# A decoder layer in fp32r pairs: V of all head groups made ahead of the passes

## What was changed

V of all groups is made before pass 0. A tile of 128 tokens of x is stationary and four groups' weights (512 columns) move through it, so a product comes out as tokens by features and needs no turn: 32 products, 16 tiles by 2 sets of four groups. ScalarE copies each to SBUF and stores it to a tensor in device memory; each pass loads its 64 x 1024 block twice, one copy per half of the partitions, and splits it from SBUF. The last four products are placed within pass 0. In a pass the turn of the probabilities comes after the second projection instead of the fourth, the first mix before the last projection, and one output product before the scores; the scores' second half alone waits for the last rotation. In the last phase the product with the signs waits for `u_low` only after its four products of `u_high`.

```diff
+        v_all = nc.dram_tensor("v_all", (G, CHUNKS, T, PAIRS, 2, D), F32, kind="Internal").ap()
+        wv_high = (w_high[:, :, 0:VGROUPS * D], wo_high[:, :, :])
+        wv_low = (w_low[:, :, 0:VGROUPS * D], wo_low[:, :, :])
+        v_out = v_raw[:, 1, :, :, :].rearrange("p r b d -> p (r b d)").rearrange("p (s c) -> p s c", s=2)
...
+            def load_v(n):
...
+                if n >= 2:
+                    sp.wait_ge(v_low_done, n - 1)
...
+                for half in range(2):
+                    sp.dma_start(v_raw[half * T:(half + 1) * T, n % 2, :, :, :], v_all[g, c])\
+                        .then_inc(v_raw_loaded[n % 2], 16)
...
+            def values_high(i):
+                q, t = v_tile(i)
+                if i < TILES:
+                    pe.wait_ge(x_low_done, t + 1)
+                if i == 0 or i == TILES:
+                    pe.wait_ge(wv_high_done, (q + 1) * VGROUPS)
+                if i >= 2:
+                    pe.wait_ge(v_copied, i - 1)
+                tok = slice(t * P, (t + 1) * P)
+                for k in range(KT):
+                    mm(ps[:, bank_v(i), :], x_high[:, k, tok], wv_high[q][:, k, :], start=(k == 0), stop=False)
+                    mm(ps[:, bank_v(i), :], x_low[:, k, tok], wv_high[q][:, k, :], start=False, stop=False)
...
+            def values_rest(i):
+                q, t = v_tile(i)
+                if i == 0 or i == TILES:
+                    pe.wait_ge(wv_low_done, (q + 1) * VGROUPS)
+                for k in range(KT):
+                    last = mm(ps[:, bank_v(i), :], x_high[:, k, t * P:(t + 1) * P], wv_low[q][:, k, :], start=False,
+                              stop=(k == KT - 1))
+                last.then_inc(v_product, 1)
...
             def score(n, first):
-                pe.wait_ge(rotated, ROPE_TILES * (n + 1))
                 if not first:
                     pe.wait_ge(masked, 2 * n)
...
-                for h in range(2):
-                    for r in range(2 * h, 2 * h + 2):
-                        for j in range(2):
+                for j in range(2):
+                    pe.wait_ge(rotated, ROPE_TILES * n + 2 * j + 3)
+                    for h in range(2):
+                        for r in range(2 * h, 2 * h + 2):
...
+            values_high(0)
+            values_high(1)
+            turn_x(2)
+            values_rest(0)
+            values_rest(1)
+            turn_x(3)
+            for i in range(2, V_PRODUCTS - V_LATE):
+                values(i)
+                if i + 2 < TILES:
+                    turn_x(i + 2)
...
                     project(j, c)
-                    if j == (REP - 1 if n > 1 else REP) and not first:
+                    if j == 1 and not first:
                         attention_a(m)
-                pe.wait_ge(cos_done, ROPE_TILES * n + REP)
-                if c == 0:
-                    pe.wait_ge(w_low_done, PROJ_TILES * (g + 1))
-                project(REP + 1, c)
-                if not first:
-                    attention_b(m)
-                pe.wait_ge(cos_done, ROPE_TILES * n + ROPE_TILES)
-                pe.wait_ge(v_copied, n + 1)
+                    if j == REP - 1 and not first:
+                        if n == 1:
+                            pe.wait_ge(v_copied, V_PRODUCTS)
+                        else:
+                            pe.wait_ge(resid_added, 4 * m)
+                        mix(m, 0)
                 if first:
-                    pe.wait_ge(x_low_done, TILES)
-                for r in range(PAIRS):
-                    last = nc.tensor.transpose(ps[:, bank_values(n), r * P:(r + 1) * P],
-                                               v_turn[:, r * P:(r + 1) * P], ident)
-                last.then_inc(v_turned, 1)
-                score(n, first)
-                if not first:
...
-                    for r in range(PAIRS):
+                    for r in range(1, PAIRS):
+                        mix(m, r)
+                    out_project(m, 0)
+                score(n, first)
+                if first:
+                    for i in range(V_PRODUCTS - 2, V_PRODUCTS):
+                        values(i)
+                if not first:
+                    for r in range(1, PAIRS):
                         out_project(m, r)
...
             def sign_product(t):
-                pe.wait_ge(u_low_done, t + 1)
+
+                pe.wait_ge(u_high_done, t + 1)
...
+                act.wait_ge(v_raw_loaded[n % 2], 32 * (n // 2 + 1))
+                copy(v_high[:, :, :, :], v_raw[:, n % 2, :, :, :]).then_inc(v_high_done, 1)
```

More of the change, by code:

```diff
@@ L46 @@
 GCOLS = (REP + 2) * D
+KQCOLS = (REP + 1) * D
+VGROUPS = C // D
 XH, LH = 8, 64
@@ L120, in decoder_layer @@
         pt = sb(one, "pt", [P, PAIRS, 2, 2 * P], F32R)
-        v_turn = sb(one, "v_turn", [P, CHUNK])
+        v_raw = sb(one, "v_raw", [P, 2, PAIRS, 2, D])
         v_high = sb(one, "v_high", [P, PAIRS, 2, D], F32R)
@@ L175, in decoder_layer @@
         x_loaded = {c: sem(f"x_loaded{c}") for c in range(1, CHUNKS)}
-        x_tile_loaded, x_rest_loaded = sem("x_tile_loaded"), sem("x_rest_loaded")
+        x_tile_loaded, x_rest_loaded = [sem("x_tile_loaded0"), sem("x_tile_loaded1")], sem("x_rest_loaded")
         const_loaded, bo_loaded = sem("const_loaded"), sem("bo_loaded")
-        wk_loaded, wqkv_loaded, wo_loaded = sem("wk_loaded"), sem("wqkv_loaded"), sem("wo_loaded")
+        wv_loaded = [sem(f"wv_loaded{i}") for i in range(VGROUPS)]
+        wqkv_loaded, wo_loaded = sem("wqkv_loaded"), sem("wo_loaded")
+        wv_high_done, wv_low_done = sem("wv_high_done"), sem("wv_low_done")
+        v_product, v_copied = sem("v_product"), sem("v_copied")
+        v_stored = [sem("v_stored0"), sem("v_stored1")]
+        v_raw_loaded = [sem("v_raw_loaded0"), sem("v_raw_loaded1")]
         tables_copied, tables_set = sem("tables_copied"), sem("tables_set")
         x_turned, x_high_done, x_low_done = sem("x_turned"), sem("x_high_done"), sem("x_low_done")
-        zeroed, biased = sem("zeroed"), sem("biased")
+        biased = sem("biased")
         w_high_done, w_low_done = sem("w_high_done"), sem("w_low_done")
@@ L270, in _, with load_wv @@
         def _(sp):
+            def load_wv(q):
+                for i in range(VGROUPS):
+                    sp.dma_start(stage[:, :, i * D:(i + 1) * D], wqkv[q * VGROUPS + i, :, :, KQCOLS:GCOLS])\
+                        .then_inc(wv_loaded[i], 16)
             sp.dma_start(const[:, :], consts).then_inc(const_loaded, 16)
[L272 to L275, removed]
+            load_piece(sp, slice(0, 1), 0, x_tile_loaded[0])
+            load_wv(0)
+            load_piece(sp, slice(1, 2), 0, x_tile_loaded[1])
+            for k in range(3):
+                load_piece(sp, slice(2, PAIRS), k, x_rest_loaded)
             for c in range(1, CHUNKS):
@@ L279, in _ @@
                                  xt[at, c * PAIRS:(c + 1) * PAIRS, :]).then_inc(x_loaded[c], 16)
[L280 removed]
+            def load_v(n):
+                if n >= 2:
+                    sp.wait_ge(v_low_done, n - 1)
+                g, c = n // CHUNKS, n % CHUNKS
+                if n == 0:
+                    for stored_half in v_stored:
+                        sp.wait_ge(stored_half, 16 * TILES)
+                if n == 1:
+                    for stored_half in v_stored:
+                        sp.wait_ge(stored_half, 16 * V_PRODUCTS)
+                for half in range(2):
+                    sp.dma_start(v_raw[half * T:(half + 1) * T, n % 2, :, :, :], v_all[g, c])\
+                        .then_inc(v_raw_loaded[n % 2], 16)
             def load_wo(g):
[L283 removed]
+                sp.wait_ge(w_low_done, ROPE_TILES * (g + 1))
                 sp.dma_start(stage_wo, wo[g]).then_inc(wo_loaded, 16)
             def load_wqkv(g):
[L287 to L289 removed]
+                if g:
+                    sp.wait_ge(wo_low_done, g)
+                    sp.wait_ge(wo_low_rest_done, g)
+                else:
+                    sp.wait_ge(wv_low_done, 2 * VGROUPS)
+                sp.dma_start(stage[:, :, :], wqkv[g, :, :, 0:KQCOLS]).then_inc(wqkv_loaded, 16)
+            sp.wait_ge(wv_low_done, VGROUPS)
+            load_wv(1)
+            sp.dma_start(bo_row, attn_bo.partition_broadcast(P)).then_inc(bo_loaded, 16)
+            load_wqkv(0)
+            load_v(0)
             load_wo(0)
+            load_v(1)
             load_wqkv(1)
+            load_v(2)
+            load_v(3)
+            load_v(4)
             for k, bias in enumerate((x_bq, x_bk)):
@@ L317, in _ @@
                 load_wqkv(g)
+                for n in range((g - 1) * CHUNKS + 2, g * CHUNKS + 1):
+                    load_v(n)
                 load_wo(g)
+                load_v(g * CHUNKS + 1)
+            load_v(ALL - 2)
+            load_v(ALL - 1)
             ct = ctx.rearrange("(i p) c -> i p c", p=P)
@@ L366, in idle_products, with turn_x @@
                     mm(ps[:, BANK_XS, :], sign_w[:, 0, 0:P], sign_w[:, 0, :], start=True, stop=True)
[L368 to L384, removed]
```

(231 more changed lines are left out.)

57 lines of the change are left out of this document (27 added, 30 removed).

## The program it belongs to

```python
# 32 sequences of T=64 tokens, C=512; H=32 query heads, G=8 groups of keys and values, D=128
q = (x @ Wq).reshape(B, T, H, D).transpose(0, 2, 1, 3)
k = (x @ Wk).reshape(B, T, G, D).transpose(0, 2, 1, 3)
v = (x @ Wv).reshape(B, T, G, D).transpose(0, 2, 1, 3)
q, k = _apply_rope(q, cos, sin), _apply_rope(k, cos, sin)
scores = where(causal, einsum('bgrtd,bgsd->bgrts', q by group, k) * D ** -0.5, -inf)
out = einsum('bgrts,bgsd->bgrtd', softmax(scores), v)
x = _layernorm(x + out by token @ Wo + bo)
x = _layernorm(x + _L0_xattn_ref(x, ctx, ctx, ...))   # attention over channels, 8 heads
x = _layernorm(x + _L0_ffn_ref(x, ...))               # routed scales around sign(weight)
```

## The kernel as it stood

| What | before |
|---|---|
| time, median of 3 runs | 1211.68 us |
| the profiled execution: its time, its span | 1214.51 us, 1212.6 us |
| TensorE busy, of the span | 1179.3 us (97%) |
| VectorE, ScalarE, GpSimd busy | 828.0, 573.6, 643.1 us |
| the chain that ended last: TensorE, VectorE, issue | 84%, 8%, 4% |
| DMA moved, mean over the span | 37.47 MB, 31 GB/s |
| granted TensorE clock, mean | 0.998 of full speed |

### One profiled run, no edit

How to read it: one execution, slowest core, us unless ns; L and a number is a source line. 1 busy time by engine, 2 the same in 40 slices (tenths; PEclk the granted TensorE clock), 3 DMA queues, 4 the chain that set the end, 5 groups by cost and what they waited for, 6 DMA issues and landing times.

```text
span 1212.6 us, 28995 instructions
## 1 busy us (share of the span) xinstructions
PE 1179.3 (97%) x12031; PEld 987.5 (81%) x12031; DVE 828.0 (68%) x1397; ACT 573.6 (47%) x1010; POOL 643.1 (53%) x610
## 2 busy tenths in 40 slices
PE   7999999999999999999999999999999999899996
PEld 5788888888888888888888888888888888777774
DVE  5756776676657565766566666756575666999994
ACT  4544444444444444444444444444444444546774
POOL 4755763364546454464336444645455543238886
PEclk9999999999999999999999999999999999999999
DMA  9100101000100110011001010001001000202212
GB/s 238 57 1 1 36 16 42 1 31 6 54 1 1 36 53 1 1 36 53 1 1 36 1 53 2 17 20 54 1 1 36 1 1 2 84 28 56 71 48 54
DMA packets 13699, 37.47 MB, mean 31 GB/s; under 512 B 3536, under 2 KB 4176, under 8 KB 11648
## 3 DMA queue, kind: packets, MB, share of 16 engines
q1 hardware_dynamic: 13248, 35.09, 9.3%
q10 hardware_dynamic: 320, 0.52, 0.2%
HBM read 31.41 MB, written 4.19 MB: 29 GB/s over the span
## 4 chain that ended last, share of the span: by engine, by line
PE 84%; DVE 8%; issue 4%; POOL 2%; DMA 1%; ACT 0%; SPq 0%; DVEq 0%; POOLq 0%; ACTq 0%
PE ps L392 14%; PE ps L394 14%; PE ps L393 14%; PE ps L425 10%; PE ps L427 9%; PE ps L426 9%; PE ps L448 4%; PE ps L415 2%; PE ps L416 2%; PE ps L402 2%; PE ps L497 1%; DMA resid<-in_x 1%; DVE x_sum L1159 1%; DVE xsum L1169 1%; DVE xsum L1210 1%
## 5 line engine op out<-in xcount | busy, mean ns | idle before, releaser
L1431 POOL TENSOR_TENSOR swapped<-swapped,tables 128x512 f32<-128x512 f32 x160 | 206.7, 1292 | 350.6 <-ACT swapped L739 346.6
L739 ACT ACTIVATE swapped<-ps 64x512 f32<-64x512 f32 x320 | 189.8, 593 | 381.4 <-PE ps L394 378.8
L392 PE MATMUL ps<-x_high,w_high 128*128 128x512 f32 x768 | 302.2, 393 | 1.8 <-DVE by_cos L1016 1.4
L394 PE MATMUL ps<-x_high,w_low 128*128 128x512 f32 x768 | 299.1, 389 | 0.0
L393 PE MATMUL ps<-x_low,w_high 128*128 128x512 f32 x768 | 299.0, 389 | 0.0
L1016 DVE TENSOR_TENSOR by_cos<-ps,tables 128x512 f32<-128x512 f32 x160 | 110.8, 692 | 250.3 <-ACT swapped L739 182.9
L425 PE MATMUL ps<-wo_high,o_high 128*128 128x512 f32 x512 | 203.3, 397 | 0.6 <-DVE o_low L958 0.6
L427 PE MATMUL ps<-wo_high,o_low 128*128 128x512 f32 x512 | 199.5, 390 | 0.0
L426 PE MATMUL ps<-wo_low,o_high 128*128 128x512 f32 x512 | 199.4, 389 | 0.0
L1439 POOL TENSOR_TENSOR q_rot<-by_cos,swapped 128x512 f32<-128x512 f32 x128 | 166.6, 1301 | 14.4 <-DVE by_cos L1016 5.2
L392 PEld LDWEIGHTS ps<-x_high,w_high 128*128 128x128 f32 x768 | 144.2, 188 | 31.6 <-DVE by_cos L1016 2.0
(11 more groups left out here) (122 smaller groups left out, 1735.4 us busy)
## 6 DMA issues: line engine op xcount, KB each, us to landing
stage<-in_wqkv SPq DMA_DIRECT2D x7, 1536.0 KB, 6.2
stage<-in_wo SPq DMA_DIRECT2D x8, 1024.0 KB, 4.8
ctx_t<-in_ctx SPq DMA_DIRECT2D x16, 256.0 KB, 2.7
out<-final SPq DMA_DIRECT2D x16, 128.0 KB, 2.4
out<-final SPq DMA_DIRECT2D x32, 64.0 KB, 2.3
resid<-in_x SPq DMA_DIRECT2D x3, 512.0 KB, 14.9
resid<-in_x SPq DMA_DIRECT2D x6, 256.0 KB, 15.7
stage<-in_wqkv SPq DMA_DIRECT2D x1, 1280.0 KB, 10.6
```

The lines of the kernel that those rows point to most:

```text
L392: mm(acc, w_high[:, k, cols], x_high[:, k, tok], start=(k == 0), stop=False)
L394: last = mm(acc, w_low[:, k, cols], x_high[:, k, tok], start=False, stop=(k == KT - 1))
L739: return nc.scalar.activation(dst, src, ACT.Copy)
L1431: gp.tensor_tensor(pairs, pairs, sin.unsqueeze(1).to_broadcast([P, 4, 2 * T]), ALU.mult)\
```

## Measured

The edit saved 0.87% of the run time.

The kernel with the change takes 1201.7 us (median of 4 runs, 1201.29 to 1203.5) beside 1212.51 us before: a ratio of 0.9913, 95% interval 0.9898 to 0.9927. That is 10.8 us less, where 17.7 us less was forecast. Each profiled execution took about 2 us more than the median of its kernel (1214.51 and 1203.5 us), so a difference of a microsecond or two between spans is not to be leaned on.

What follows compares the result with a forecast made beforehand. TensorE was taken to bound the kernel where the change acts. From 1211.7 us, 17 for the turn and 2 at the start came off and 1.5 for switches was added: 1194 us, range 1186 to 1203 us.

Steps and rivals of the forecast that it cites:

- what leaves TensorE's queue leaves the time: In a mid-kernel pass of 32.21 us without TensorE idle time, removed work shortens the time unless another engine becomes limiting.
- The size of the turn: In each pass, V's four transposes go: 0.53 us a pass, 17 us over 32 passes.
- switches between product shapes: In the passes, the new order was to cost 1 to 2 us in all.
- The start: Before the passes, V's products cover x's transposes and the other weights' loading: 0 to 4 us gained, 2 in the middle.
- The rival: Each pass waits about 0.8 us for rotations or the softmax, giving 1220 us; chance of slower 0.05.
- The margin ahead of the half of the scores that needs the last rotation: Before the scores' second half in a pass, GpSimd's last rotation was to end some 0.4 us ahead.

## Afterwards

### Why the time fell, and by less than forecast

**The main cause is shown.** V no longer comes out of TensorE as features by tokens, so the four transposes that turned it in each of 32 passes (one group of heads, 512 tokens) are gone, from a queue that had no idle time in most passes. A pass fell from 32.21 to 29.10 us, of which 2.72 us (twelve matmuls) only moved ahead of the passes: 0.39 us gained. With four idle transposes put back ahead of the scores of 31 passes the kernel took 1.0009 times the time before (0.9999 to 1.0018), against 0.9913 (0.9898 to 0.9927) with the change: the turn's time accounts for the whole gain, and what else changed comes to about nothing on balance. That step of the forecast, that what leaves TensorE's queue leaves the time, was right.

**The size of the turn was too large.** It was taken as 0.53 us a pass, 17 us in all, from the start of the turn to the start of the scores. The transposes put back cost 0.44 us a pass, since the product that now stands ahead of the scores pays 0.09 us for the switch (0.32 us to the start of the scores, 0.23 to the start of a transpose). For the turn less the switches between product shapes 15.5 us were forecast; 32 x 0.39 gives 12.5.

**The start was on the wrong side.** 2 us of gain were counted, with the stores beside the incoming x named as a risk and not priced. The first product did come earlier, at 12.85 and not at 14.33 us, but its successors start 0.43 us apart until 14.7 us, the step of the lower clock level (1.2 GHz), where 0.23 is usual; the profile's clock row shows no fall there. A wait of 1.43 us in pass 1 stayed, with 1.32. Then V's copies had two places in SBUF, and a place came free only when its stores had landed: 8.1 us for each of the first, beside a median of 2.5. ScalarE stood 6.45 us, the split of x stood behind it, TensorE stood 2.86 us and then ran at a mean granted clock of 0.73 for some microseconds. Up to the scores of pass 1 the start lost 2.0 us on balance, 2.9 without the two turns that it no longer has (2 x 0.44). With four places in SBUF for the first eight copies the kernel took 0.9861 times the time before, and the scores of pass 1 came 4.7 us earlier, though the stores took as long to land. So it was the wait for a place that cost this, not late loads of x; without it the start gains 1.8 us beside the turns, close to the 2 forecast.

The Trainium skill, "Trainium Kernel Development and Optimization", Key Constraints, says that DMAs issued from the queues of SyncE, ScalarE and GpSimd all run on the same 16 DMA engines and interleave. The trace agrees as far as it goes: from 19.60 to 28.50 us, while V's first stores were under way, the loads in SyncE's queue took 95.5% and the stores in ScalarE's queue 15.6% of the time of the 16 engines. It does not name the engine that served a packet, and no run here parts a store's wait in the queues from its own latency.

**The end lost 1.4 us that the forecast did not have.** After the last pass TensorE waited 0.49 us for the normalised probabilities and 2.09 us for the queries of the cross attention, both from VectorE; before, the second wait was 0.42 us. Against that, the 0.7 us that the products with the signs had waited for `u_low` are gone. One output product had moved ahead of the last scores, so less of TensorE's work stood between them and the tail. This is read from the traces and was not tried.

**2.9 us came unforeseen.** In the kernel before, six passes were longer than 32.21 us, up to 33.09 and 3.9 us in all, from waits of about half a microsecond that the profile puts to no engine or to VectorE. They did not come again; against them stand 1.0 us of new waits for GpSimd. It was not the turn that made them: with the four transposes put back, each of 30 passes took 29.54 us, none longer. Which part of the change removed them stays open. That the time lies inside the stated range of 1186 to 1203 us is luck to this extent: without these 2.9 us it would have been about 1204.6 us.

The account closes: -14.6 in the passes, +2.0 at the start, +1.4 at the end, -11.2 us of span.

**The rival happened only in small.** It had each pass wait 0.8 us for rotations or for the softmax. The margin ahead of the half of the scores that needs the last rotation was judged as 0.4 us. In most passes it measured 0.8 us; but in every fourth it was gone, because GpSimd first splits the output weights there, and TensorE waited 0.1 to 0.2 us in each of these seven. The softmax was no limit: it was normalised at 481.6 us, 4.3 us ahead of the turn of the probabilities at 485.94. How narrow the margin is shows when the output product goes behind the scores: TensorE then waits 1.7 to 3.1 us for GpSimd in every pass, and the kernel takes 1.0658 times the time before.

### What to carry to other kernels

Where one engine has no idle time in a loop, an instruction taken out of its queue is worth what the pass gets shorter, so price it from the start of the instruction before to the start of the one after, with the switch that its neighbours will pay without it. A product hoisted out of a loop also leaves a hole: look at what another engine finished behind it, and put other work there. When results are stored while inputs still stream in, give the stores enough places that the engine which issues them does not wait for a landing, above all when the same engine also feeds the next inputs.

### What was not expected of the hardware

- One wait was worth more than its length. After TensorE stood 2.86 us, the granted clock was 0.73 on average from 30 to 34 us and 0.85 from 34 to 38; a 512-column product took 0.42 to 0.43 us from start to start in the slow part, beside 0.23, as the lower of the two levels (1.2 and 2.4 GHz) gives, and the step from 30.43 to the next tile's first product, 4.8 us, was 1.6 us longer than its neighbours' 3.2. With the wait gone, both stretches show 1.00.
- Waits of one length did not always have this effect. With the scores ahead of the output products, TensorE waited 3.1 us in seven passes, of which six ran at a mean clock of 0.95 and one at 1.00, and 1.7 to 2.2 us in 24, of which five showed the fall and the others none.
- A 128 KB store with rows of 512 bytes took 8.1 us to land while x and weights streamed in (255 GB/s in all), beside a median of 2.5 us over all 64.
- Scores (products of 32 and 64 columns) start 0.32 us after a 512-column product, and a transpose 0.23 us after it.
